# A new block order of the first adjacency sweep with 32 whole blocks, row degrees begun from a pair, and 1/degree applied by ScalarE

## What was changed

The list of the first pass has 32 whole blocks in place of 39; six blocks of that pass are ONE in place of none, 26 serve two passes in place of 25; the rows and columns come in another order, and x is loaded and split in the order in which columns are first needed. DVE begins a row's degree sum with one addition of its first two half blocks in place of a copy and an addition. ACT writes the weighted rows times 1/degree from PSUM to SBUF, and DVE adds the self rows to that in one instruction, in place of four on DVE that did both. A bank is given back after ACT's step. The position tables are renumbered to match.

```diff
-    FIRST_ORDER = (
-        [(0, i, q, WHOLE) for q in range(7) for i in (0, 1)]
-        + [(0, 0, 7, WHOLE)] + [(0, 2, q, WHOLE) for q in range(5)] + [(0, 1, 7, WHOLE)]
...
+    FIRST_ORDER = [
+        (0, 1, 0, WHOLE), (0, 0, 0, WHOLE), (0, 1, 1, WHOLE), (0, 0, 1, WHOLE), (0, 1, 5, WHOLE), (0, 0, 7, WHOLE),
+        (0, 0, 5, WHOLE), (0, 1, 4, WHOLE), (0, 0, 4, WHOLE), (0, 0, 3, WHOLE), (0, 0, 6, WHOLE), (0, 0, 2, WHOLE),
+        (0, 1, 2, WHOLE), (0, 1, 3, ONE), (0, 2, 5, WHOLE), (0, 1, 6, WHOLE), (0, 1, 7, WHOLE), (0, 2, 2, WHOLE),
+        (0, 2, 6, WHOLE), (0, 2, 3, ONE), (0, 2, 7, WHOLE), (0, 3, 5, WHOLE), (0, 2, 1, WHOLE), (0, 2, 4, WHOLE),
+        (0, 2, 0, BOTH), (0, 3, 6, WHOLE), (0, 3, 1, BOTH), (0, 4, 0, BOTH), (0, 4, 4, WHOLE), (0, 3, 2, BOTH),
+        (0, 3, 3, ONE), (0, 4, 7, WHOLE), (0, 3, 0, BOTH), (0, 3, 4, ONE), (0, 3, 7, WHOLE), (0, 4, 1, BOTH),
+        (0, 5, 0, FIRST), (0, 5, 6, WHOLE), (0, 4, 2, BOTH), (0, 4, 5, WHOLE), (0, 5, 2, BOTH), (0, 4, 3, BOTH),
+        (0, 4, 6, WHOLE), (0, 5, 1, FIRST), (0, 5, 0, SECOND), (0, 5, 4, FIRST), (0, 6, 2, FIRST), (0, 5, 1, SECOND),
+        (0, 5, 3, FIRST), (1, 4, 4, ONE), (0, 5, 3, SECOND), (0, 5, 5, WHOLE), (0, 6, 6, WHOLE), (0, 6, 4, FIRST),
+        (0, 6, 2, SECOND), (0, 5, 7, ONE), (0, 6, 3, BOTH), (0, 6, 5, FIRST), (0, 5, 4, SECOND), (0, 7, 4, BOTH),
+        (0, 6, 1, FIRST), (0, 6, 7, WHOLE), (0, 6, 0, BOTH), (0, 7, 0, BOTH), (0, 6, 1, SECOND), (0, 6, 4, SECOND),
+        (0, 7, 3, BOTH), (0, 7, 5, BOTH), (0, 7, 6, FIRST), (0, 7, 7, ONE), (0, 7, 2, BOTH), (0, 7, 1, BOTH),
+        (1, 3, 3, ONE), (1, 2, 2, ONE), (0, 7, 6, SECOND), (0, 6, 5, SECOND)
+    ]
...
+    DEG_NO = {g: d for d, g in enumerate(g for g in DEG_STEPS if g not in DEG_FIRST.values())}
+    DEG_NO.update({g: DEG_NO[g + 1] for r, g in DEG_FIRST.items()})
...
-                if g % 4 == 0 and g // 4 < CHUNKS:
-                    load_x(g // 4)
+                if g in X_FIRST:
+                    load_x(k)
...
-                        pe.wait_ge(y_ready, BPC * (m + 1))
+                        pe.wait_ge(scaled_ready, BPC * (m + 1))
...
+                if p == 0 and u == SCALED_AT[m]:
+                    act.wait_ge(rdeg_ready, m + 1)
+                    act.wait_ge(z_done, m + 1)
+                    if m > 1:
+                        act.wait_ge(edge_norm_ready, BPC * (m - 1))
+                    for b in range(BPC):
+                        blk = slice(b * D, (b + 1) * D)
+                        nc.scalar.activation(t_y[:, m % 2, blk], acc[:, BANK["z", m], blk], ACT.Identity,
+                                             scale=rdeg[:, b:b + 1]).then_inc(scaled_ready, 1)
...
                 if g == DEG_FIRST[r]:
+                    return
+                if g == DEG_FIRST[r] + 1:
                     if r > 1:
                         dve.wait_ge(deg_ready, r - 1)
-                    nc.vector.tensor_copy(sums, src).then_inc(deg_step, 1)
+                    nc.vector.tensor_tensor(sums, raw[:, (g - 1) % RAW, :], src, ALU.add).then_inc(deg_step, 1)
...
                 if p == 0 and u == BIAS_AT[m]:
-                    dve.wait_ge(rdeg_ready, m + 1)
-                    if m > 1:
-                        dve.wait_ge(edge_norm_ready, BPC * (m - 1))
-                    dve.wait_ge(z_done, m + 1)
+                    dve.wait_ge(scaled_ready, BPC * (m + 1))
                     dve.wait_ge(rows_out, m + 1)
-                    for b in range(BPC):
-                        blk = slice(b * D, (b + 1) * D)
-                        nc.vector.scalar_tensor_tensor(out=y[:, blk], in0=acc[:, BANK["z", m], blk], scalar=rdeg[:, b:b + 1],
-                                                       in1=t_aux[:, blk], op0=ALU.mult,
-                                                       op1=ALU.add).then_inc(y_ready, 1)
+                    nc.vector.tensor_tensor(y, y, t_aux[:], ALU.add).then_inc(y_ready, 1)
```

More of the change, by code:

```diff
@@ L105, in bass_gnn_residual_norm_kernel @@
     PRODUCTS = []
+    TAKEN = set()
     for s in range(PASSES):
@@ L112, in bass_gnn_residual_norm_kernel @@
                 continue
-            if (p, chunk(p, i), chunk(p, q)) in [step[:3] for step in STEPS]:
+            if (p, chunk(p, i), chunk(p, q)) in TAKEN:
                 continue
+            TAKEN.add((p, chunk(p, i), chunk(p, q)))
+            if kind in (BOTH, FIRST):
+                TAKEN.add((p + 1, chunk(p, i), chunk(p, q)))
             g = len(STEPS)
@@ L125, in bass_gnn_residual_norm_kernel @@
     SPLIT_STEP = list(SPLIT_NO)
-    DEG_NO = {g: d for d, g in enumerate(g for g in range(TOTAL) if STEPS[g][0] == 0)}
-    DEG_FIRST = {STEPS[g][1]: g for g in reversed(DEG_NO)}
-    DEG_LAST = {STEPS[g][1]: g for g in DEG_NO}
+    DEG_STEPS = [g for g in range(TOTAL) if STEPS[g][0] == 0]
+    DEG_FIRST = {STEPS[g][1]: g for g in reversed(DEG_STEPS)}
+    DEG_LAST = {STEPS[g][1]: g for g in DEG_STEPS}
+    DEG_NO = {g: d for d, g in enumerate(g for g in DEG_STEPS if g not in DEG_FIRST.values())}
+    DEG_NO.update({g: DEG_NO[g + 1] for r, g in DEG_FIRST.items()})
     EARLY_NO = {g: e for e, g in enumerate(g for g, ahead in PRODUCTS if ahead)}
     LAST_USE = {g: at for at, (g, ahead) in enumerate(PRODUCTS)}
-    RESIDUAL_FROM = max(DEG_NO) + 1
+    X_FIRST = {}
+    for g in range(TOTAL):
+        if STEPS[g][0] == 0 and STEPS[g][2] not in X_FIRST.values():
+            X_FIRST[g] = STEPS[g][2]
+    X_ORDER = list(X_FIRST.values())
+    RESIDUAL_FROM = max(DEG_STEPS) + 1
     SUM_OF = [(STEPS[g][0] + ahead, STEPS[g][1]) for g, ahead in PRODUCTS]
@@ L161, in bass_gnn_residual_norm_kernel @@
     ROWS_AT = [
-        21, 36, 47, 62, 81, 105, 125, 153
+        21, 31, 42, 59, 88, 111, 138, 158
     ]
     DEGREES_AT = [
-        30, 41, 53, 74, 98, 117, 145, 173
+        25, 35, 52, 80, 103, 130, 150, 178
     ]
     WEIGHT_AT = [
-        32, 43, 57, 76, 100, 120, 148, 176, 192, 196, 200, 220, 238, 260, 278, 304, 318, 322, 326, 348, 366,
+        26, 37, 54, 83, 106, 133, 153, 180, 194, 198, 202, 220, 238, 260, 278, 304, 318, 322, 326, 348, 366,
         388, 406, 432, 446, 450, 454, 476, 494, 516, 534, 560, 574, 578, 582, 604, 622, 644, 662, 702, 720, 726,
@@ L172, in bass_gnn_residual_norm_kernel @@
     X_HI_AT = [
-        422, 423, 424, 425, 426, 427, 429, 430
+        205, 206, 207, 208, 209, 210, 211, 212
     ]
     SELF_AT = [
-        428, 433, 437, 509, 605, 757, 853, 981
+        213, 308, 389, 485, 646, 764, 916, 1004
     ]
     SUM_AT = [
[3 rows of a table removed]
[3 rows of a table added]
     ]
     SILU_AT = 32 * [None] + [
-        3062, 3100, 3134, 3230, 3310, 3405, 3486, 3734, 3878, 3918, 3958, 3990, 4021, 4046, 4145, 4147
+        3046, 3084, 3118, 3214, 3294, 3389, 3470, 3718, 3862, 3902, 3942, 3973, 4005, 4030, 4128, 4130
     ]
     SCALE_AT = [
[1 row of a table removed]
[1 row of a table added]
         None, None, None, None, None, None, None, None, None, None, None, None, None, None, None, None, None,
[1 row of a table removed]
[1 row of a table added]
     ]
     OP_HI_AT = [
-        434, 438, 510, 606, 758, 854, 982, 1118, 1237, 1254, 1294, 1382, 1462, 1550, 1630, 1750, 1814, 1853,
-        1886, 1982, 2062, 2158, 2238, 2334, 2485, 2510, 2518, 2630, 2710, 2798, 2878, 2998, 3069, 3102, 3142,
-        3238, 3318, 3406, 3494, 3742
+        309, 390, 494, 662, 766, 918, 1006, 1150, 1245, 1270, 1278, 1366, 1446, 1534, 1614, 1734, 1798, 1837,
+        1870, 1966, 2046, 2142, 2222, 2318, 2469, 2494, 2502, 2614, 2694, 2782, 2862, 2982, 3053, 3086, 3126,
+        3222, 3302, 3390, 3478, 3726
     ]
     X_LO_AT = [
-        6, 38, 70, 102, 134, 166, 198, 230
+        6, 38, 70, 86, 118, 150, 166, 182
     ]
     RDEG_AT = [
-        270, 366, 462, 574, 694, 790, 918, 1054
+        214, 302, 430, 590, 710, 854, 950, 1070
     ]
     BIAS_AT = [
[3 rows of a table removed]
[3 rows of a table added]
     ]
     RESIDUAL_AT = 40 * [None] + [
-        3878, 3910, 3942, 3974, 3990, 4046, 4145, 4146
+        3862, 3894, 3926, 3958, 3974, 4030, 4128, 4129
     ]
     NORM_AT = [
[3 rows of a table removed]
[3 rows of a table added]
     ]
     OP_AT = [
-        334, 422, 510, 606, 734, 830, 958, 1118, 1206, 1230, 1270, 1374, 1462, 1550, 1630, 1734, 1806, 1846,
-        1870, 1982, 2062, 2158, 2238, 2334, 2454, 2470, 2502, 2630, 2710, 2798, 2878, 2982, 3070, 3102, 3134,
-        3238, 3318, 3406, 3494, 3742
+        278, 366, 486, 670, 774, 934, 990, 1150, 1214, 1230, 1262, 1366, 1446, 1534, 1614, 1718, 1790, 1830,
+        1862, 1966, 2046, 2142, 2222, 2318, 2438, 2454, 2486, 2614, 2694, 2782, 2862, 2966, 3054, 3086, 3118,
+        3222, 3302, 3390, 3478, 3726
+    ]
+    SCALED_AT = [
+        306, 387, 470, 622, 734, 886, 966, 1102
     ]
@@ L236, in bass_gnn_residual_norm_kernel @@
         for user in users:
+            if not free:
+                held.sort(key=lambda h: h[0])
+                free.append(held.pop(0)[1:])
             BANK[user], BEFORE[user] = free.pop(0)
```

(40 more changed lines are left out.)

## What the kernel has to compute

```python
# L0
deg = jnp.clip(jnp.sum(adj, axis=1, keepdims=True), 1.0)
y   = x @ W_self + (adj @ x / deg) @ W_neigh
x   = layernorm(x + y)
# L1
x   = layernorm(x + relu(adj @ (x @ kernel) + bias))
# L2
h   = relu(adj @ (x @ W1) + b1)
h   = relu(adj @ (h @ W2) + b2)
x   = layernorm(x + h)
# L3
x1  = swish((adj @ x) @ W + b)
x2  = swish((adj @ x1) @ W + b)
x   = layernorm(x + x2)
```

## Baseline

| quantity | value |
|---|---|
| time, median of 3 runs | 1150.82 us (1150.64 to 1151.54) |
| the profiled execution: time / span | 1149.44 us / 1147.3 us |
| PE (matmul) busy | 1134.8 us, 99% of the span |
| DVE busy | 827.3 us, 72% |
| ACT busy | 550.5 us, 48% |
| loads of `raw` (512 KB each) | 518 |
| matmuls of whole blocks (L444) | 312, 139.6 us busy |
| chain that ended last | PE 98%, DVE 1% |
| mean DMA rate | 244 GB/s |

### Its profile

How to read it: one execution, slowest core, us unless ns; L and a number is a source line. 1 busy time by engine, 2 the same in 40 slices (tenths; PEclk the granted TensorE clock), 3 DMA queues, 4 the chain that set the end, 5 groups by cost and what they waited for, 6 DMA issues and landing times.

```text
span 1147.3 us, 13933 instructions
## 1 busy us (share of the span) xinstructions
PE 1134.8 (99%) x4968; PEld 894.9 (78%) x4968; DVE 827.3 (72%) x1109; ACT 550.5 (48%) x624; POOL 70.6 (6%) x49
## 2 busy tenths in 40 slices
PE   8999999999999999999999999999999999999997
PEld 3455767778788888888888888888888888888886
DVE  6878879899799666585545388666668454677887
ACT  1112334444565444474444375444457444566875
POOL 0000000000121111000000000000000000000121
PEclk9999999999999999999999999999999999999999
DMA  9987666665768656596655586666659665787885
GB/s 348 339 310 271 230 227 231 217 231 186 286 249 301 213 190 213 170 342 239 214 204 189 181 303 251 228 208 206 222 186 341 207 200 190 250 332 275 310 275 180
DMA packets 82642, 279.45 MB, mean 244 GB/s; under 512 B 8848, under 2 KB 14224, under 8 KB 82576
## 3 DMA queue, kind: packets, MB, share of 16 engines
q1 hardware_dynamic: 76288, 273.97, 67.6%
q10 hardware_dynamic: 6288, 4.59, 1.3%
HBM read 276.43 MB, written 2.10 MB: 243 GB/s over the span
## 4 chain that ended last, share of the span: by engine, by line
PE 98%; DVE 1%; DMA 0%; ACT 0%; issue 0%; SPq 0%
PE acc L456 27%; PE acc L461 27%; PE acc L457 27%; PE acc L444 12%; PE acc L493 4%; PE acc L471 1%; PE acc L479 1%; DMA raw<-adj_tiles 0%; ACT t_x L600 0%; DVE adj_lo L797 0%; DVE x_rows L767 0%; DVE stats L694 0%; DVE stats L675 0%; DVE t_y L691 0%; PE acc L506 0%; DVE t_y L744 0%
## 5 line engine op out<-in xcount | busy, mean ns | idle before, releaser
L797 DVE TENSOR_TENSOR adj_lo<-raw,adj_hi 128x1024 fp32r<-128x1024 f32 x419 | 509.8, 1231 | 254.1 <-ACT adj_hi L644 239.7
L644 ACT CAST adj_hi<-raw 128x1024 fp32r<-128x1024 f32 x419 | 438.6, 1051 | 400.3 <-PE acc L461 246.9
L456 PE MATMUL acc<-adj_hi,op_hi 128*128 128x512 f32 x1336 | 529.7, 396 | 0.0
L457 PE MATMUL acc<-adj_hi,op_lo 128*128 128x512 f32 x1336 | 520.4, 390 | 0.0
L461 PE MATMUL acc<-adj_lo,op_hi 128*128 128x512 f32 x1336 | 411.7, 389 | 0.2 <-DVE adj_lo L797 0.2
L456 PEld LDWEIGHTS acc<-adj_hi,op_hi 128*128 128x128 f32 x1336 | 251.0, 188 | 53.5 <-issue 3.1
L457 PEld LDWEIGHTS acc<-adj_hi,op_lo 128*128 128x128 f32 x1336 | 251.0, 188 | 53.3 <-issue 3.1
L461 PEld LDWEIGHTS acc<-adj_lo,op_hi 128*128 128x128 f32 x1336 | 250.7, 188 | 53.3 <-DVE adj_lo L797 0.6
L664 DVE TENSOR_TENSOR deg_part<-deg_part,raw 128x1024 f32<-128x1024 f32 x120 | 146.6, 1222 | 19.6 <-DMA raw<-adj_tiles 15.3
L444 PE MATMUL acc<-raw,x_rows 128*128 128x512 f32 x312 | 139.6, 599 | 5.3 <-DMA raw<-adj_tiles 5.3
L820 POOL TENSOR_TENSOR rstd<-var_eps,minus_half 128x4 f32<-128x4 f32 x31 | 56.5, 1822 | 1063.6 <-DVE var_eps L680 1063.6
(11 more groups left out here) (60 smaller groups left out, 301.7 us busy)
## 6 DMA issues: line engine op xcount, KB each, us to landing
raw<-adj_tiles SPq DMA_DIRECT2D x518, 512.0 KB, 4.8
x_rows<-x_blocks SPq DMA_DIRECT2D x8, 256.0 KB, 5.7
xt<-x_t ACTq DMA_DIRECT2D x8, 256.0 KB, 4.7
out<-t_x ACTq DMA_DIRECT2D x7, 256.0 KB, 4.4
out<-xt SPq DMA_DIRECT2D x2, 128.0 KB, 1.9
w<-W ACTq DMA_DIRECT2D x2, 64.0 KB, 5.0
b<-b ACTq DMA_DIRECT2D x2, 64.0 KB, 7.1
w_res<-W_self ACTq DMA_DIRECT2D x1, 64.0 KB, 4.0
```

Of the source, the lines that this page charges most:

```text
L456: nc.tensor.matmul(bank, op_block(op_hi, p, j), a_hi, start=first and b == 0, stop=False)
L457: nc.tensor.matmul(bank, op_block(op_lo, p, j), a_hi, start=False, stop=False)
L644: nc.scalar.copy(split_hi(s), raw[:, g % RAW, :]).then_inc(hi_ready, 1)
L797: nc.vector.tensor_tensor(split_lo(s), raw[:, g % RAW, :], split_hi(s).bitcast(fp32), ALU.subtract).then_inc(lo_ready, 1)
```

## On the chip

New time over old: 0.9959, so close to no change.

The changed kernel took 1146.18 us (median of 6 runs, 1145.06 to 1147.1), the kernel before 1150.73 us (6 runs, 1149.95 to 1152.01). The ratio is 0.9959, with a 95% interval of 0.9946 to 0.9972: 3.2 to 6.2 us less.

What follows compares the result with a forecast made beforehand. The prediction took TensorE to set the time throughout the first sweep. Seven blocks turned split save 5.0 us there, waits take about one us, so 4 us remain: 1146.7 us, between 1145.0 and 1151.5 us.

Steps and rivals of the forecast that it cites:

- 4 of 5 us kept: Whole kernel: of 5.0 us less TensorE time, small waits take about one us, leaving 4 us and 1146.7 us.
- main term: TensorE, first sweep: seven block products go from whole to split, 7 x (3.43 - 2.72) = 5.0 us less.
- the paired addition and ACT's scaling pay for the seven blocks on DVE: DVE, first sweep: 17 us more subtractions, partly offset by 5.5 us of copies and fewer PSUM instructions; some 8 us more.
- the spread of the split blocks keeps TensorE's waits to about one us: First sweep: mixing blocks split for one pass and for two holds TensorE's waits for lo parts to about one us.
- the loads are no limit after the start: Loads after the start: they do not limit the kernel, so one load pair fewer in all helps nothing.
- eight x chunks within twelve blocks may cost a fraction of a us at the start: Start of the first sweep: eight x chunks loaded within the first twelve blocks may cost a fraction of a us.
- The strongest way to the other side: Last two thirds of first sweep: busy DVE makes TensorE wait 8 to 10 us, about 1155 us; slower by over 0.2%: 0.15.

## Review

### Why the prediction was right, and where it missed

**The main cause.** The kernel became faster because seven block products of the first sweep went from whole (float32, straight from the loaded block) to split (three products of hi and lo parts) on TensorE, which is busy for all of that sweep but for 5.3 us at the first load and 1.4 us at one block. With the new order alone and the old DVE work the kernel took 1146.74 us, with the DVE and ACT work alone 1150.72 us, and with the new order but 38 whole blocks 1150.15 us, against 1150.51 us before on that chip. Between two fixed places of the chain that ended last, with otherwise the same work between them, 33 whole blocks took 311.59 us and 39 took 315.97 us: 4.38 us for six blocks, 0.73 us each.

**The forecast of 1146.7 us (4 of 5 us kept)** met 1146.18 us, 4.6 us less than before. Its main term, 5.0 us for seven blocks at 3.43 us whole and 2.72 us split, held: a whole block takes 3.43 us in the chain of the kernel after too, a split half 1.36 us. A float32 matmul of 512 columns takes two records of 0.43 us, 0.86 us in all, where three products of parts take 3 x 0.227 = 0.68 us. The Trainium skill, in "FP8 and Floating Point Precision", section "TensorE Precision Notes", says that true float32 takes four passes through the array. The trace agrees in the price, 0.86 us being 3.8 times 0.227 us.

**That the paired addition and ACT's scaling pay for the seven blocks on DVE** (a net 8 us more for DVE in the sweep) was a step too many. The size was near: in the first 300 us DVE is busy for 255.7 us after and 249.4 us before, 6.3 us more. The two changes do lighten DVE, by 6.5 us from 60 to 300 us (222.18 us busy with the old work, 215.66 us with the new), but with the old work put back TensorE waited for nothing in that stretch, and the time stayed at 1146.74 us. So DVE busy for 93% of a stretch did not stand in TensorE's way. That split blocks ready ahead of TensorE covered the dense places is likely but not shown.

**That the spread of the split blocks keeps TensorE's waits to about one us, and that the loads are no limit after the start** gave a wait of the right order for the wrong reason, so the closeness of the total is in part luck. The prediction looked for the wait at DVE, late in the sweep. In the trace it stands at 56.6 us, behind a load: a half block of the first block that is split for this sweep alone was wanted at once, but landed only at 56.83 us, 10.24 us after its issue where the median is 4.8 us. Its cast took another 1.05 us, TensorE stood for 1.4 us, and its weight loads then waited 0.43 us for the subtraction. With that one block whole again the load came no sooner, but the wait was gone, as a whole half block was asked for only at 57.55 us and needs no cast. The same stretch of work took 1.32 us less, though TensorE had 0.71 us more to do; so the wait cost some 2.0 us in that execution, the slowest of the six that were timed (1147.1 us). The timed runs, 1146.0 us for that kernel and 1146.18 us for the change, do not show the difference, and how long the wait is in the other executions stays open.

**That eight x chunks within twelve blocks may cost a fraction of a us at the start** was not shown. The first 84 matmul records took 38.66 us after the change and 37.88 us before it, but 38.50 us in the old order with its old x loads and only the DVE and ACT work new, so a start of that length needs no new x loads.

**The strongest way to the other side**, 1155 us from 8 to 10 us of waits for the lo parts, did not come: TensorE's matmuls waited for DVE once, 0.2 us, in the kernel before and in the kernel after alike, and the one new wait of any length for a lo part is the 0.43 us behind the late load.

### What to carry to other kernels

Where TensorE is busy all the time, count its time by the kind of work, not by instructions: two ways to make the same product at 3.43 and 2.72 us are a price list, and the mix can be moved towards the cheaper one as long as the engines that prepare it keep up. Lightening a busy engine next to the path is worth nothing until a run shows the path waiting for it. A change of some tenths of a per cent is best read between two places in the chain with the same work between them, as the start alone moved by up to 1.4 us, over 0.1% of the time, between the executions here.

### What the runs showed of the hardware

The first matmuls of an execution ran at half the later pace, and for how long differed between executions. Some weight loads of the kernel before, at the turn of the pace (start us, us, engine line op, idle before):

```profile
7.14 0.34 PEld L444 LDWEIGHTS acc<-raw,x_rows 128*128 128x128 f32 x1 [0.52 <-issue]
8.00 0.33 PEld L444 LDWEIGHTS acc<-raw,x_rows 128*128 128x128 f32 x1 [0.52 <-issue]
8.68 0.19 PEld L444 LDWEIGHTS acc<-raw,x_rows 128*128 128x128 f32 x1 [0.35 <-issue]
9.11 0.19 PEld L444 LDWEIGHTS acc<-raw,x_rows 128*128 128x128 f32 x1 [0.24 <-issue]
```

and of the kernel after:

```profile
8.80 0.34 PEld L464 LDWEIGHTS acc<-raw,x_rows 128*128 128x128 f32 x1 [0.52 <-issue]
9.66 0.34 PEld L464 LDWEIGHTS acc<-raw,x_rows 128*128 128x128 f32 x1 [0.52 <-issue]
10.28 0.19 PEld L464 LDWEIGHTS acc<-raw,x_rows 128*128 128x128 f32 x1 [0.29 <-issue]
10.71 0.19 PEld L464 LDWEIGHTS acc<-raw,x_rows 128*128 128x128 f32 x1 [0.24 <-issue]
```

They come 0.86 us apart at first and 0.43 us later; the pace doubles at about 8.5 us in the one and 10.2 us in the other, though TensorE's first matmul stands at 5.3 us in both. Some 1.7 us more at half pace are about 0.8 us of work lost, which is the 38.66 against 37.88 us for the first 84 records. TensorE had done nothing before. The halved pace fits the lower of its two levels, 1.2 against 2.4 GHz, though the profile's column of the granted clock reads 1.00 from 5 to 12 us in both; that the clock is the cause is argued from the pace alone. The Trainium skill, in "TensorE: Matmul & The Clock Gate", Part 1, says that an idle array starts at 1.2 GHz; the rows agree in their pace.

The first load also landed at differing times: TensorE's first matmul waited 5.3 us in the traces of before and after, and 5.9 us with the new order and the old DVE work. Together these two, the landing and the slow pace, moved the end of the first 84 matmul records between 43.18 and 44.57 us in the six traces of this case; the old order stands at 43.18 us with its old DVE work and at 44.31 us with the new, so this is no effect of the order.
